# A graph-attention and mixture-of-experts kernel: shared expert ahead of the expert blocks, which add their weighted rows into the output in HBM

### Which function is being tuned?

```python
# x (128, 64, 256) f32, adj (128, 64, 64); 8192 rows of 256 in all
x = x + gat(layernorm(x), adj, W, a)      # 64-node graph attention, elu
x = x + ffn(layernorm(x), ...)

def ffn(x, gate_w, w1, w2, sg_gate, sg_up, sg_down):
    logits = xf @ gate_w.T                                  # 8 experts
    topk_w, idx = top_k(logits, 2); topk_w = softmax(topk_w)
    comb = zeros((n, 8)).at[arange(n)[:, None], idx].add(topk_w)
    h = silu(einsum('td,ehd->teh', xf, w1))                 # hidden 512
    eo = einsum('teh,edh->ted', h, w2)
    routed = einsum('te,ted->td', comb, eo)                 # only 2 of 8 count
    shared = silu(xf @ sg_gate.T) * (xf @ sg_up.T) @ sg_down.T
    return routed + shared
```

### What was edited?

The order becomes `part_a`, `part_c`, `part_b`. A row scattered to an expert's region is now 265 floats long: 256 values, its 8 expert weights (0 where not chosen), and its row number. Those weights are computed in `part_a`. `part_c` writes residual plus shared expert to the output. `part_b` multiplies each result row by its weight and adds it into the output in HBM by an accumulating indirect DMA, two per block; a block's accumulations wait until those of the block before have landed. Unused rows carry row numbers of 256 extra output rows. The w2 weights are loaded at the end of `part_a` and split on GpSimd in `part_c`; the w1 weights are loaded in `part_c`; the shared expert's weights are loaded at the start of `part_a`.

```diff
-    regions = nc.dram_tensor("regions", [E * REG, D], F32, kind="Internal").ap()
+    regions = nc.dram_tensor("regions", [E * REG + BT, DX], F32, kind="Internal").ap()   # DX = D + E + 1
...
         part_a(nc, top, sem, locals())
+        part_c(nc, top, sem, locals())
         part_b(nc, top, sem, locals())
-        part_c(nc, top, sem, locals())
...
 # part_a, SyncE
             sp.dma_start(gw[:], gate_wT).then_inc(S["a_wload"], 16)
+            sp.dma_start(s_raw.rearrange("p m c -> p (m c)"), shared).then_inc(s_loaded, 16)
...
-            for e in range(4):
-                sp.dma_start(w_raw[:, e], experts[:, e, WC:2 * WC]).then_inc(w2_loaded[e], 16)
+            for g in range(2):
+                sp.wait_ge(S["xT_stored"][g], 32)
+                sp.dma_start(xT[:, g], xT_dram[:, g]).then_inc(xT_loaded[g], 32)
+            for e in range(E):
+                sp.dma_start(w_lo[:, e * WC:(e + 1) * WC].bitcast(F32), experts[:, e, WC:2 * WC]).then_inc(w2_loaded[e], 16)
...
 # part_a, GpSimd, per group
                 if inside(i - 2, NG):
+                    pool.wait_ge(S["xn2_ready"], i - 1)
+                    hold(pool, S["pool_held"])
+                    ids = xn2[:, (slot + 2) % 4, :, D + E:DX]
+                    pool.tensor_scalar(ids, ids, float(4 * TG), None, ALU.add).then_inc(S["ids_ready"], 1)
+                    pool.wait_ge(S["ids_ready"], i - 1)
                     pool.wait_ge(S["rows_ready"], i - 1)
...
 # part_a, VectorE, per group (with one Exp on ScalarE between)
+                    ch.step(dve.tensor_reduce(logit_max[:], L, AX.X, ALU.max))
+                    dve.tensor_tensor(logit_cen[:], L, logit_max..., ALU.subtract).then_inc(S["lcen_ready"], 1)
+                    ch.step(dve.tensor_tensor(top_exp[:], logit_exp[:], chosen[:]..., ALU.mult))
+                    ch.step(dve.tensor_reduce(top_sum[:], top_exp[:], AX.X, ALU.add))
+                    ch.step(dve.reciprocal(top_inv[:], top_sum[:]))
+                    ch.step(dve.tensor_tensor(xn2[:, slot, :, D:D + E], top_exp[:], top_inv..., ALU.mult))
-                    ch.step(dve.tensor_copy(dst, stash[:]))
...
 # part_b, GpSimd (the w2 split moves from here to part_c)
+            def meta(j, slot):
+                pool.wait_ge(S["rows_loaded"][slot], through(j, slot, 16, of=4))
+                wait_if(pool, S["y_scaled"], (j - 3) * BP)
+                hold(pool, S["held"])
+                number = pool.value_load(tile_num[0:1, bass.ds(j, 1)], min_val=1, max_val=E)
+                pool.tensor_copy(row_weight[:, slot].unsqueeze(2), rows[:, slot, :, bass.ds(number + (D - 1), 1)])
+                pool.tensor_copy(row_id[:, slot].unsqueeze(2), rows[:, slot, :, D + E:DX]).then_inc(S["meta_ready"], 1)
+
+            def add(j, slot):
+                pool.wait_ge(S["meta_ready"], j + 1)
+                wait_if(pool, S["added"], j * PER_BLOCK)
+                for t in range(BP):
+                    pool.wait_ge(S["y_scaled"], j * BP + (t + 1))
+                    hold(pool, S["held"])
+                    pool.indirect_dma_start(
+                        out=out, out_offset=bass.IndirectOffsetOnAxis(ap=row_id[:, slot, t:t + 1], axis=0),
+                        in_=y_sb[:, slot % 2, t], in_offset=None, compute_op=ALU.add).then_inc(S["added"], 16)
+
+            def body(j, slot):
+                if inside(j + 1, NB):
+                    meta(j + 1, (slot + 1) % 4)
+                if inside(j - 1, NB):
+                    add(j - 1, (slot + 3) % 4)
...
 # part_b, VectorE
-                    wait_if(dve, S["y_stored"][1 - par], through(j - 3, 1 - par, 16))
+                    dve.wait_ge(S["meta_ready"], j)
+                    wait_if(dve, S["added"], (j - 2) * PER_BLOCK)
                     for t in range(BP):
                         dve.wait_ge(S["y_ready"], (j - 1) * BP + (t + 1))
-                        dve.tensor_copy(y_sb[:, 1 - par, t], ps_Y[:, t, 0:D]).then_inc(S["y_copied"], 1)
+                        dve.tensor_scalar(y_sb[:, 1 - par, t], ps_Y[:, t, 0:D], row_weight[:, (slot + 3) % 4, t:t + 1], None,
+                                          ALU.mult).then_inc(S["y_scaled"], 1)
...
 # part_c: the 8 gathers per group on GpSimd are gone, and on VectorE
-                for t in range(2 * h, 2 * h + 2):
-                    ch.step(dve.scalar_tensor_tensor(out=out_sb[:, par, t], in0=y_in[:, par, 0, t], scalar=weights_l[:, par, t:t + 1],
-                                                     in1=out_sb[:, par, t], op0=ALU.mult, op1=ALU.add))
-                ch.wait()
-                for t in range(2 * h, 2 * h + 2):
-                    dve.scalar_tensor_tensor(out=out_sb[:, par, t], in0=y_in[:, par, 1, t], scalar=weights_l[:, par, GT + t:GT + t + 1],
-                                             in1=out_sb[:, par, t], op0=ALU.mult, op1=ALU.add).then_inc(S["out_ready"], 1)
...
 # part_c, GpSimd
+            for e in range(E):
+                c = slice(e * WC, (e + 1) * WC)
+                pool.wait_ge(w2_loaded[e], 16)
+                pool.tensor_copy(w_hi[:, c], w_lo[:, c].bitcast(F32)).then_inc(S["w2_hi_ready"], 1)
+                pool.wait_ge(S["w2_hi_ready"], e + 1)
+                pool.tensor_tensor(w_lo[:, c], w_lo[:, c].bitcast(F32), w_hi[:, c].bitcast(F32), ALU.subtract)
```

More of the change, by code:

```diff
@@ L94, in keep @@
             return top.enter_context(nc.sbuf_tensor(name, shape, dt))
-        w_raw = keep("w_raw", [P, 4, WC])
-        w2_loaded = [sem(f"w2_loaded_{n}") for n in range(4)]
+        w_lo = keep("w_lo", [P, E * WC], F32R)
+        up_raw = keep("up_raw", [P, E * WC])
+        s_raw = up_raw[:, (E - 3) * WC:E * WC].rearrange("p (m c) -> p m c", m=3)
+        up_loaded = [sem(f"up_loaded_{n}") for n in range(E)]
+        w2_loaded = [sem(f"w2_loaded_{n}") for n in range(E)]
         ident = keep("ident", [P, P])
-        stash_all = keep("stash_all", [P, NG, ST])
         tile_row = keep("tile_row", [P, NB], I32)
         tile_exp = keep("tile_exp", [P, NB], I32)
-        offset = keep("offset", [P, E])
-        gap = keep("gap", [P, NG, GT])
         tile_num = keep("tile_num", [P, NB], I32)
-        row_of = keep("row_of", [P, NG, 2 * GT], U32)
-        weight_of = keep("weight_of", [P, NG, 2 * GT])
-        gap_exp = keep("gap_exp", [P, NG, GT])
         xT = keep("xT", [P, 2, KD, TG])
@@ L121, in part_a @@
     T, D, N, E, KD, GT, TG, NG = (v[k] for k in ("T", "D", "N", "E", "KD", "GT", "TG", "NG"))
-    REG, NB, WC, BT = v["REG"], v["NB"], v["WC"], v["BT"]
+    REG, NB, WC, BT, DX = v["REG"], v["NB"], v["WC"], v["BT"], v["DX"]
     ST_L, ST_OH, ST_POS, ST = v["ST_L"], v["ST_OH"], v["ST_POS"], v["ST"]
[L124 to L127, removed]
+    ident, tile_row, tile_exp, tile_num = v["ident"], v["tile_row"], v["tile_exp"], v["tile_num"]
+    w_lo, w2_loaded, experts, s_raw, s_loaded, shared = (v[k] for k in ("w_lo", "w2_loaded", "experts", "s_raw", "s_loaded", "shared"))
+    out = v["out"]
+    regions, x2_dram, xT_dram, xT, xT_loaded = (v[k] for k in ("regions", "x2_dram", "xT_dram", "xT", "xT_loaded"))
     WX = D + 2
@@ L149, in part_a @@
         jrow_row = sb("jrow_row", [P, NB])
-        zero_rows = sb("zero_rows", [P, BT // P, D])
+        zero_rows = sb("zero_rows", [P, BT // P, DX])
+        pad_ids = sb("pad_ids", [P, BT // P], I32)
+        ids_i = sb("ids_i", [P, 4, GT], I32)
+        offset = sb("offset", [P, E])
         w_ext = sb("w_ext", [P, KD, WX])
@@ L188, in part_a @@
         x2 = sb("x2", [P, 2, GT, D])
-        xn2 = sb("xn2", [P, 4, GT, D])
+        xn2 = sb("xn2", [P, 4, GT, DX])
+        logit_max = sb("logit_max", [P, GT])
+        logit_cen = sb("logit_cen", [P, GT, E])
+        logit_exp = sb("logit_exp", [P, GT, E])
+        top_exp = sb("top_exp", [P, GT, E])
+        top_sum = sb("top_sum", [P, GT])
+        top_inv = sb("top_inv", [P, GT])
         xn2T = sb("xn2T", [P, 2, KD, TG])
@@ L291, in _ @@
                 sp.dma_start(regions[bass.ds(first, BT), :].rearrange("(t p) d -> p t d", p=P), zero_rows[:]).then_inc(S["padded"], 16)
-            sp.wait_ge(S["padded"], 16 * E)
+            sp.dma_start(regions[E * REG:E * REG + BT, :].rearrange("(t p) d -> p t d", p=P), zero_rows[:]).then_inc(S["padded"], 16)
+            sp.dma_start(out[T:T + BT, :].rearrange("(t p) d -> p t d", p=P), zero_rows[:, :, 0:D]).then_inc(S["padded"], 16)
+            sp.wait_ge(S["padded"], 16 * (E + 2))
             for par in range(2):
@@ L373, in normed @@
                 for t in tiles:
-                    last = act.activation(dst[:, t], src[:, par, t], ACT.Identity,
+                    last = act.activation(dst[:, t, 0:D], src[:, par, t], ACT.Identity,
                                           bias=shift[:, par, t:t + 1], scale=rstd[:, par, t:t + 1])
@@ L384, in body @@
                 par = slot % 2
-                U, X, Y, V, Q = i + 3, i + 2, i + 1, i, i - 1
-                hasU, hasX, hasY, hasV, hasQ = (inside(g, NG) for g in (U, X, Y, V, Q))
```

(96 more changed lines are left out.)

148 lines of the change are left out of this document (47 added, 101 removed).

### Where does the old version spend its time?

How to read it: one execution, slowest core, us unless ns; L and a number is a source line. 1 busy time by engine, 2 the same in 40 slices (tenths; PEclk the granted TensorE clock), 3 DMA queues, 4 the chain that set the end, 5 groups by cost and what they waited for, 6 DMA issues and landing times. The chain is left out here.

```text
span 1049.0 us, 21189 instructions
## 1 busy us (share of the span) xinstructions
PE 926.2 (88%) x6348; PEld 855.7 (82%) x6349; DVE 696.0 (66%) x1556; ACT 516.8 (49%) x899; POOL 366.9 (35%) x425
## 2 busy tenths in 40 slices
PE   4787887777606999999999999999979999999997
PEld 3576675666506999999999999999968888888887
DVE  3787787777437766566666666666756776767776
ACT  3565555554305565666556655666553333333331
POOL 3247777776659300000000000000025454645452
PEclk9898889786557999999999999999989999999999
DMA  5365576454477422222222222222135454545433
GB/s 150 93 199 187 201 236 211 175 200 152 162 266 291 149 89 83 82 88 90 80 80 90 84 86 80 90 82 88 61 98 170 145 168 136 192 137 168 155 106 121
DMA packets 111432, 144.71 MB, mean 138 GB/s; under 512 B 17184, under 2 KB 96800, under 8 KB 111264
## 3 DMA queue, kind: packets, MB, share of 16 engines
q1 hardware_dynamic: 98384, 106.98, 31.6%
q0 software_dynamic: 13008, 37.24, 10.1%
HBM read 81.53 MB, written 62.65 MB: 137 GB/s over the span
## 5 line engine op out<-in xcount | busy, mean ns | idle before, releaser
L1156 POOL DMA_INDIRECT y_in<-expert_rows,rows_l x128 | 134.9, 1054 | 548.0 <-issue 462.5
L1033 PE MATMUL ps_H<-xT_hi,up_hi 128*128 128x256 f32 x568 | 162.5, 286 | 8.5 <-DVE xT_lo L992 8.5
L1056 PE MATMUL ps_Y<-w_hi,hT_hi 128*128 x568 | 166.4, 293 | 1.1 <-DVE y_sb L1003 1.1
L914 ACT ACTIVATE hid<-ps_H 128x512 f32<-128x512 f32 x142 | 84.9, 598 | 166.5 <-PE ps_H L1033 166.5
L975 DVE TENSOR_TENSOR hT_lo<-hid,hT_hi 128x512 fp32r<-128x512 f32 x142 | 104.3, 735 | 93.6 <-ACT hT_hi L921 93.6
L1033 PE MATMUL ps_H<-xT_lo,up_hi 128*128 128x256 f32 x568 | 162.1, 285 | 0.0
L1033 PE MATMUL ps_H<-xT_hi,up_lo 128*128 128x256 f32 x568 | 162.0, 285 | 0.0
L1056 PE MATMUL ps_Y<-w_lo,hT_hi 128*128 x568 | 160.7, 283 | 0.0
L1056 PE MATMUL ps_Y<-w_hi,hT_lo 128*128 x568 | 160.6, 283 | 0.0
L346 POOL DMA_INDIRECT regions<-xn,scatter_row x128 | 134.5, 1051 | 52.7 <-issue 48.4
L981 DVE TENSOR_TENSOR up_lo<-up_raw,up_hi 128x1024 fp32r<-128x1024 f32 x71 | 93.6, 1319 | 42.2 <-ACT up_hi L907 42.2
(11 more groups left out here) (169 smaller groups left out, 2116.7 us busy)
## 6 DMA issues: line engine op xcount, KB each, us to landing
rows<-regions SPq DMA_DIRECT2D x71, 256.0 KB
expert_rows<-y_sb SPq DMA_DIRECT2D x71, 256.0 KB
x_sb<-in_x SPq DMA_DIRECT2D x16, 512.0 KB
x_again<-in_x SPq DMA_DIRECT2D x16, 512.0 KB
x_rows<-x SPq DMA_DIRECT2D x16, 512.0 KB
xn_cols<-xn2T SPq DMA_DIRECT2D x16, 512.0 KB
xT<-xn_cols SPq DMA_DIRECT2D x16, 512.0 KB
x_in<-x_rows SPq DMA_DIRECT2D x16, 512.0 KB
```

What stands on the lines that cost most here:

```text
L914: act.activation(hid[:, ks], ps_H[:, ks], ACT.Silu).then_inc(S["silu_ready"], 1)
L1033: last = pe.matmul(ps_H[:, b], lhs[:, par, col], rhs[:, par, k], start=(n == 0), stop=(n == 3 * KD - 1))
L1056: last = pe.matmul(ps_Y[:, t, 0:D], lhs[:, 1 - par, k, t * P:(t + 1) * P], rhs[:, bass.ds(base + k * D, D)], start=(n == 0), stop=(n == 3 ...
L1156: pool.indirect_dma_start(out=y_in[:, par, s, t], out_offset=None, in_=y_dram, in_offset=bass.IndirectOffsetOnAxis(ap=rows_l[:, par, c:c + ...
```

### How fast was the old version?

| | |
|---|---|
| median of 3 runs | 1047.91 us |
| the profiled execution | 1050.8 us |
| its span | 1049.0 us |
| TensorE matmul (PE) busy | 926.2 us, 88% |
| VectorE (DVE) busy | 696.0 us, 66% |
| ScalarE (ACT) busy | 516.8 us, 49% |
| GpSimd (POOL) busy | 366.9 us, 35% |
| HBM read, written | 81.53 MB, 62.65 MB |

### What did the forecast say?

TensorE was taken to bound both matmul stages, leaving only the seams, attention stage and accumulating writes to count. The terms, -12 + 6 + 1.5 + 1 + 3, came to nearly nothing: 1048 us, between 1030 and 1098.

### What happened to the run time?

Slower: a run takes 9.1% more time than it did.

The kernel became slower: 1142.36 us (median of 4 runs, 1141.2 to 1145.69) against 1047.37 us beside it on the same chip, a ratio of 1.0912 with a 95% interval of 1.0888 to 1.0936. The profiled execution has a span of 1139.1 us, 90.1 us more than before.

The account below looks back on a forecast made before the run.

Parts of the forecast that it names:

- The stages bound by TensorE: Shared expert and experts: TensorE is always busy, so moving gathers, weighted sums and a multiply changes neither stage's length.
- The chain's size: Experts: two accumulations issue in about 2.3 us, a plain pair takes at most about 5.5; adding just fits under 6.17.
- The rival that the prediction named: Experts: landing takes 1 us too long, the chain paces 71 blocks at about 6.9 us, kernel near 1100; slower 0.43.
- The gain at the first seam: After the attention stage: the experts' slow start goes, as the shared expert starts on loaded weights; gain about 12 us.
- the row numbers: Attention stage: GpSimd adds row numbers with two waits in 16 groups, about 0.4 us each, costing 6 us.
- the set-up: Start of the kernel: a longer set-up and an earlier shared-weight load cost 1 to 2 us.
- The second seam: Shared expert to experts: waits for the store and then for rows, about 3 us more than the old seam.
- the split beside the shared expert: Shared expert: splitting the weights beside it costs 1 us.

### Why was the prediction wrong?

**The main cause of the outcome.** The kernel went from 1047.4 to 1142.4 us because the accumulations into the output form one serial chain over 71 blocks, and a link of it takes 6.5 to 7.5 us where TensorE needs 6.17. With plain writes in place of the adds and every wait kept, the kernel took 1064.7 us; with every add kept but even and odd blocks adding into two tensors, so that each block waited for the one before the last, 1067.2 us (adding up the two tensors left out). In both TensorE had no gap from 700 to 1000 us. About 78 us of the 95 hang on the chain. The remaining 17 us lie at the seams, where one stage ends and the next begins.

**The stages bound by TensorE.** The prediction held that taking work off VectorE and GpSimd would not shorten the shared expert. Right: 578 matmuls in 100 us before and after. That the multiply and the copies would not lengthen the experts was right too: with plain writes a block took 6.16 us.

**The chain's size, the step that failed.** A block issues two accumulations, and the next block waits for their landing. The prediction put the two issues at about 2.3 us and a plain pair, landing included, at 5.5 us at most, and estimated that the adding pair "just fits" under TensorE's 6.17 us a block. It took the mechanism into account but sized the accumulation by a plain scatter. Measured: a plain link would be 4.6 us (1.27 to the second issue, 2.5 to its landing, 0.85 to the next issue), so the bound for the plain pair was even generous. An undisturbed accumulation takes 1.55 us to issue instead of 0.97 and lands after 3.8 us instead of 2.5: 1.86 + 3.8 + 0.83 = 6.5 us, which is what early blocks show (in the kernel after, first issues at 648.14, 654.63 and 661.14 us). That alone is 0.3 us too much a block, 23 us in 71.

**What the prediction had no term for.** The chain then slowed to 7.5 us. For the first blocks TensorE ran ahead of the chain. Once both buffers of weighted rows were full, VectorE was released by the same landing as GpSimd, and its work began just where GpSimd issues: the median issue rose from 1.55 to 2.03 us and the landing from 3.8 to 4.2. In the trace of the kernel after, 81 of the 142 issues took over 1.65 us, and each of the 81 began while VectorE ran a subtraction with both inputs in SBUF. At 1.55 us each the 142 would take 220.1 us; they took 264.8. From the first block's first issue to the last block's (626.3 to 1130.85 us) the 70 links took 504.6 us, 50 more than 70 x 6.5, and the stretched issues are 45 of these 50; the other 5 are not accounted for.

With adds alternating between two tensors no issue was stretched. With the single chain kept and four buffers of weighted rows instead of two, the kernel still took 1112 us or more: VectorE was then released by GpSimd's copies, and a stretched issue of 2.4 us returned at another place. Yet the stretched issues were fewer: the issues took 26.5 us less with four buffers than with two (238.3 against 264.8), and the chain from its first issue to its last 26.8 us less (479.6 against 506.4). No run took the stretch away altogether and kept the chain; that about 45 us of the 78 are the stretch and the rest the link of 6.5 us itself is this sum, not a run.

**The rival that the prediction named.** It gave a landing 1 us too long, about 6.9 us a block, and 1100 us. That was the right mechanism and direction, at about half its size: 7.1 to 7.5 us a block, and 1142 us. The range ended at 1098 and the chance of slower was 0.43; both trusted an unmeasured estimate, while the bound for plain writes stood only 0.7 us from the limit and 71 blocks would repeat any excess.

**The gain at the first seam.** Forecast about 12 us, since the next stage would start on loaded weights. Measured: the first product after the attention stage, now the shared expert's, came at 327.3 us instead of 321.0. The stage's start to its first product did shrink, from 11.6 to 5.6 us, and in the run with plain writes the experts took 441.8 us from first to last product instead of 446.8, so 11 us were gained as forecast. But the attention stage ended later. Its last scatter began 3.9 us later (forecast 6 for the row numbers and 1 to 2 for the set-up); in the traces of six kernels with this attention stage it began 3.4 to 9.5 us later than in the one trace before, so this term is only roughly known. And from there to the next stage it took 12.6 us instead of 4.3. All eight w2 loads, instead of four, had been put ahead of ten pad transfers (zeros written into unused rows), and the DMA engines were full from 300 to 320 us. With adds alternating between two tensors, moving those loads into the shared expert took the kernel from 1064.4 to 1052.9 us, and this wait from 11.4 to 6.2 us. The prediction had no term for this wait, which is +8 us.

**The second seam and the split beside the shared expert.** The change from the shared expert to the experts was forecast to cost +3, the weight split beside the shared expert +1; measured +5.2 and +2.8. At that seam TensorE waited 8.0 us for the stored output, the barrier and the first rows of the experts. With the w2 loads moved, and the split with them, the shared expert took 269.7 us instead of 273.1.

All these terms together were forecast at nearly nothing. In the run with plain writes they came to +13.2 us of span (1062.2 against 1049.0), and by the medians to +18 (1064.7 against 1046.6), as the one traced run before was among its slower ones.

### What carries over to other kernels?

A read-modify-write that must be serial sets a pace: price one link (the delay from a landing to the next issue, the issues, their landing) against the period of the engine that bounds the stage, before anything else, and by a measured accumulation and not by a plain scatter. If it comes near, break the chain in two, by alternating targets, rather than adding buffers behind it. Here the first gave 1067 us and the second 1112 or more; but the two targets must still be added up, which no run paid for, and even with the loads moved as well (1052.9 us against 1047.5) the kernel was not faster than before. A load moved off one stage lands in another: check that the DMA queues have room there, above all just ahead of a barrier.

### What did the runs show of the hardware?

- An indirect DMA of 128 rows of 1 KB that adds into HBM took 1.55 us to issue and 3.8 us from the start of the issue to landing; one that writes took 0.97 and 2.5 us.
- At the same rate (86 and 87 GB/s from 700 to 1000 us) the DMA engines were busy for 0.54 of the time with adds, alternating between two tensors, and 0.29 with writes. Over the whole kernel the software queue counted 26,592 packets with adds and 12,960 with writes.
- An issue on GpSimd that begins while VectorE runs a subtraction of two SBUF tiles is stretched by nearly what is left of it: 2.40 us instead of 1.55 where 0.97 us of the subtraction were left (with four buffers, at 838.90 us). One that began 0.3 us ahead of such a subtraction (in the kernel after, 648.14 and 648.45) took its usual 1.55 us. Where the subtraction had begun only 0.02 us earlier both were seen: 1.55 us at 654.63 and 2.63 us at 812.00. Issues that began during a subtraction with one input in PSUM (`xT_lo`, at 634.67 and 840.89, with 0.6 us left) or during the multiply out of PSUM took 1.55 us. The Trainium skill (SBUF — State Buffer, Who interferes with whom) says that a VectorE instruction with two SBUF inputs contends with a GpSimd instruction that reads SBUF, and that issue order decides who blocks. The traces agree on both, with these numbers, but for the close starts at 654.63.
- In the kernel after, VectorE resumed at 809.39 us, when a landing was due (805.01 + 4.3); GpSimd's next issue, which the same landing releases, came at 810.12, 0.73 us behind VectorE; in other blocks up to 0.85 us behind the landing. What it does in that time the profile does not show.
